# Transposing the inverse row sums amid the scores of the second attention, apart from the value products

## The diff under test

The spreading of the inverse row sums of a group (GpSimd) is done in one piece, ahead of keeping the next group's blocks; two more buffers (`rden_more`) serve it in the first two groups. The transposes leave `weigh` and become `lay_out`, which `places` puts amid the scores; the two products of a pair of turns then follow each other. The waits for the turn two before (`pc_done`) and for the addition of the previous output (`x_added`) move with the transposes; the products wait for ScalarE's copy (`rows_ready`). ScalarE copies at the same places, and VectorE's multiplication waits for the product as well.

```diff
@@ -1485,12 +1485,23 @@
         groups, heads_to, turns_to = softmax.groups, softmax.heads_to, softmax.turns_to
         NG = len(groups)
         TURNS = NH // PER
-        MIDDLE = 5
 
         def halves(g):
 
             turns = range(turns_to[g], turns_to[g + 1]) if 0 <= g < NG else range(0)
             return (turns[:2], turns[2:]) if len(turns) == TURNS else (turns[:0], turns)
+
+        def coming(g):
+
+            return range(heads_to[g + 1], heads_to[g + 2]) if g + 1 < NG else range(0)
+
+        def places(g):
+
+            count = len(coming(g))
+            if halves(g - 1)[0]:
+                return (4, 6, count) if g - 2 in last_of else (2, 5, count - 1)
+            after_y = Y_AFTER + 1 if g - 2 in last_of and len(halves(g - 1)[1]) > 1 else 2
+            return None, None, max(after_y, count - 3) if 1 <= g < NG - 1 else None
 
         last_of = {g: group.i for g, group in enumerate(groups) if g + 1 == NG or groups[g + 1].i != group.i}
 
@@ -1501,6 +1512,7 @@
         spare = G.xnT[:].rearrange("p k b t -> p (k b t)")
         pcT = spare[:, 0:PAIRS * P].rearrange("p (n t) -> p n t", n=PAIRS)
         rden_wide = spare[:, PAIRS * P:PAIRS * P + 2 * PER * KVL].rearrange("p (r u c) -> p r u c", r=2, u=PER)
+        rden_more = G.xn[:, TILES // 2:TILES // 2 + 2].rearrange("p r (u c) -> p r u c", u=PER)
         rden_rows = spare[:, PAIRS * P + 2 * PER * KVL:].rearrange("p (r t) -> p r t", r=2)
         softmax.score = ph.ps("score", [P, BANKS * BLK])
         y = pv[:, 1, 0]
@@ -1518,6 +1530,10 @@
         x_added = ph.sem("x_added")
         run, blocks = softmax.run, softmax.blocks
 
+        def wide(n):
+
+            return (rden_more if n < 2 * TURNS and n % TURNS >= 2 else rden_wide)[:, n % 2]
+
         def kept_to(g):
 
             return 1 + 4 * (g + 1)
@@ -1557,20 +1573,21 @@
                     wait_free(pool, g)
                     n = run(g)
                     if g >= 1:
-                        pool.wait_ge(wide_ready, turns_to[g - 1] + min(2, groups[g - 1].turns))
+                        pool.wait_ge(wide_ready, turns_to[g])
                     for a in range(4):
                         pool.wait_ge(kept, kept_to(g - 1) + a)
                         at = (slice(QUAD * a, QUAD * (a + 1)), slice(a * n, (a + 1) * n))
                         nc.gpsimd.tensor_copy(flatT[g % 2][at], flat[g % 2][at]).then_inc(kept, 1)
 
-                def widen(g, turns):
-
+                def widen(g):
+
+                    pool.wait_ge(kept, kept_to(g))
                     pool.wait_ge(rden_done, g + 1)
-                    for turn in turns:
+                    for turn in range(groups[g].turns):
                         n = turns_to[g] + turn
-                        if n >= 2:
-                            pool.wait_ge(laid_out, n - 1)
-                        nc.gpsimd.tensor_copy(rden_wide[:, n % 2], spread(rden[:, g % 2, PER * turn:PER * (turn + 1)].unsqueeze(2), [P, PER, KVL]))\
+                        if n >= TURNS:
+                            pool.wait_ge(laid_out, n - 3 if n < 2 * TURNS else n - 1)
+                        nc.gpsimd.tensor_copy(wide(n), spread(rden[:, g % 2, PER * turn:PER * (turn + 1)].unsqueeze(2), [P, PER, KVL]))\
                             .then_inc(wide_ready, 1)
 
                 for n in range(NBLOCKS):
@@ -1579,13 +1596,11 @@
                 ins.then_inc(kept, 1)
                 keep(0)
                 for g in range(NG):
-                    pool.wait_ge(kept, kept_to(g))
-                    widen(g, range(min(2, groups[g].turns)))
+                    widen(g)
                     if g + 1 < NG:
                         keep(g + 1)
-                        pool.wait_ge(kept, kept_to(g + 1))
-                    widen(g, range(2, groups[g].turns))
                     if g >= 2 and last_of.get(g - 2, 0) % LANES:
+                        pool.wait_ge(kept, kept_to(min(g + 1, NG - 1)))
                         nx.rstd(pool, last_of[g - 2] // LANES)
                 block.leave(pool, "gpsimd")
                 nx.rstd(pool, NBLOCKS - 1)
@@ -1607,6 +1622,19 @@
                             block.meet(pe, other)
                     softmax.scores(pe, n)
 
+                def lay_out(g, turns):
+
+                    for n in turns:
+                        pe.wait_ge(wide_ready, n + 1)
+                        if n >= 2:
+                            pe.wait_ge(pc_done, n - 1)
+                        if n % TURNS == 1 and groups[g].i:
+                            pe.wait_ge(x_added, groups[g].i)
+                        for pair in range(2):
+                            ins = nc.tensor.transpose(pv[:, n % 2, 1, pair * P:(pair + 1) * P],
+                                                      wide(n)[:, 2 * pair:2 * pair + 2].rearrange("p u c -> p (u c)"), G.ident[:])
+                        ins.then_inc(laid_out, 1)
+
                 def weigh(g, turns):
 
                     i = groups[g].i
@@ -1615,21 +1643,13 @@
                     pe.wait_ge(kept, kept_to(g))
                     for n in turns:
                         turn = n - turns_to[g]
-                        if n >= 2:
-                            pe.wait_ge(pc_done, n - 1)
-                        if n % TURNS == 1 and i:
-                            pe.wait_ge(x_added, i)
+                        pe.wait_ge(rows_ready, n + 1)
                         for t in range(i + 1):
                             for k in range(2):
                                 ins = nc.tensor.matmul(pv[k * KVL:(k + 1) * KVL, n % 2, 0], W.c[:, b, t],
                                                        probsT[:, :, t, PER * turn + k:PER * (turn + 1):2],
                                                        start=(t == 0), stop=(t == i), skip_group_check=True)
                         ins.then_inc(pv_done, 1)
-                        pe.wait_ge(wide_ready, n + 1)
-                        for pair in range(2):
-                            ins = nc.tensor.transpose(pv[:, n % 2, 1, pair * P:(pair + 1) * P],
-                                                      rden_wide[:, n % 2, 2 * pair:2 * pair + 2].rearrange("p u c -> p (u c)"), G.ident[:])
-                        ins.then_inc(laid_out, 1)
 
                 def output(i):
 
@@ -1639,19 +1659,26 @@
                     ins.then_inc(y_done, 1)
 
                 for g in range(NG + 2):
-                    coming = range(heads_to[g + 1], heads_to[g + 2]) if g + 1 < NG else range(0)
-                    for n in coming[:Y_AFTER]:
-                        scores(n)
-                    if g - 2 in last_of:
-                        output(last_of[g - 2])
-                    for n in coming[Y_AFTER:MIDDLE]:
-                        scores(n)
-                    if halves(g - 1)[0]:
-                        weigh(g - 1, halves(g - 1)[0])
-                    for n in coming[MIDDLE:]:
-                        scores(n)
-                    if 1 <= g <= NG:
-                        weigh(g - 1, halves(g - 1)[1])
+                    first, second = halves(g - 1)
+                    first_laid, first_weighed, second_laid = places(g)
+                    count = len(coming(g))
+                    for at in range(count + 1):
+                        if at == min(Y_AFTER, count) and g - 2 in last_of:
+                            output(last_of[g - 2])
+                        if at == first_laid:
+                            lay_out(g - 1, first)
+                        if at == first_weighed:
+                            weigh(g - 1, first)
+                        if at == second_laid:
+                            lay_out(g - 1, second)
+                        if at < count:
+                            scores(coming(g)[at])
+                    if g == NG - 2:
+                        lay_out(g, halves(g)[1])
+                    if second:
+                        weigh(g - 1, second)
+                    if g == NG - 1:
+                        lay_out(g, halves(g)[1])
 
             @block.scalar
             def _(act):
@@ -1670,18 +1697,22 @@
 
                 for n in range(EARLY_HEADS, NH):
                     exponential(0, n)
-                for g in range(NG + 1):
-                    if g + 1 < NG:
-                        for at, n in enumerate(range(heads_to[g + 1], heads_to[g + 2])):
-                            if at == MIDDLE:
-                                for turn in halves(g - 1)[0]:
-                                    lay_rows(turn)
-                            exponential(g + 1, n)
+                for g in range(NG):
+                    first, second = halves(g - 1)
+                    first_laid, first_weighed, second_laid = places(g)
+                    count = len(coming(g))
+                    for at in range(count + 1):
+                        for place, turns in ((first_laid, first), (second_laid, second)):
+                            for turn in turns if at == place else ():
+                                lay_rows(turn)
```

(19 more changed lines are left out.)

## The program it belongs to

```python
c = x @ W_c                                   # 64 wide, shared by all heads
cp = x @ W_cp
q = concat([cp @ W_qc, rope(cp @ W_qr)])      # per head
k = concat([c @ W_kc, rope(x @ W_kr)])
v = c @ W_v                                   # per head, 128 wide
scores = where(causal, -inf, q @ k.T / sqrt(192))
probs = softmax(scores)
out = concat_heads(probs @ v + sparse_part) @ W_o
```

## Where the time went without the edit

| | |
|---|---|
| median of 3 runs (lowest, highest) | 938.55 us (936.73, 1018.8) |
| profiled execution, its time / its span | 939.46 / 937.7 us |
| busy over the span: PE, DVE, ACT, POOL | 876.3, 587.9, 361.1, 265.8 us |
| PE busy in 425 to 625 us (mostly this attention) | 194.5 of 200 us |
| DVE busy in the same stretch | 163.9 of 200 us |
| masked maximum (line 1318), x112 | 91.2 us, mean 827 ns |
| value products (line 1624), x576 | 379 ns median of one, pipelined |
| copy of the transposed sums (line 1669), x32 | median 372 ns |
| multiplication (line 1699), x32 | median 419 ns; 14.5 us idle before, 5 times, ended by the copy of line 1669 |
| waits of PE for transfers in the attention | 5.3 us, nearly all in one wait of 4.8 us |

### Profiler output for the unedited kernel

The page is one execution under the profiler, slowest core; times in us unless marked ns, Lnnn a source line. Parts: engine busy times, 40 slices in busy tenths (PEclk is TensorE's granted clock), DMA queues, the critical chain, the costliest instruction groups (busy, mean ns, idle before and its releaser), DMA issues.

```text
span 937.7 us, 12201 instructions; the slowest of 8 cores (931.8 to 937.7 us)
## 1 busy us (share of the span) xinstructions
PE 876.3 (93%) x4164; PEld 563.7 (60%) x4164; DVE 587.9 (63%) x1329; ACT 361.1 (39%) x755; POOL 265.8 (28%) x354
## 2 busy tenths in 40 slices
PE   5899999999999899979999899997999998999996
PEld 4577777686787454545565555454354376665655
DVE  6663763663616577796869698972352356736685
ACT  1543443433422546564544344531432224332151
POOL 2210320311215255553434334431221320102141
PEclk9999999999999999999999999999999999999999
DMA  8800000000003100044555755654700000000000
GB/s 274 273 1 1 1 2 0 1 1 0 1 1 80 57 0 1 0 102 102 131 148 129 166 131 127 143 122 124 226 1 1 0 1 1 1 1 1 1 1 11
DMA packets 32733, 55.40 MB, mean 59 GB/s; under 512 B 8088, under 2 KB 20640, under 8 KB 32544
## 3 DMA queue, kind: packets, MB, share of 16 engines
q1 hardware_dynamic: 32384, 53.85, 21.9%
q10 hardware_dynamic: 288, 0.79, 0.3%
HBM read 26.04 MB, written 0.26 MB: 28 GB/s over the span
## 4 chain that ended last, share of the span: by engine, by line
PE 68%; DVE 16%; issue 5%; DMA 2%; ACT 2%; PEld 2%; PEldq 2%; SPq 1%; ACTq 0%; POOL 0%; POOLq 0%; DVEq 0%
PE l1a_score L1310 10%; PE l1q_pv L1624 5%; PE l0a_proj L428 5%; PE l0a_y L537 5%; PE l0a_pv L498 4%; PE f2b_hid L2735 3%; PE f1b_hid L1917 3%; PE l0a_score L480 3%; PE l1q_pv L1638 2%; PE f1b_hid L1928 2%; DVE l0a_rope_b L659 2%; DVE l0a_rope_b L660 2%; PE f2b_out L2765 2%; DVE l1a_score L1318 2%; DVE l0a_rope_a L658 2%
## 5 line engine op out<-in xcount | busy, mean ns | idle before, releaser
L1318 DVE CUSTOM_DVE_ANT_0 l1a_score<-l1a_score,l1w_future 128x256 f32<-128x256 f32 (+6 forms) x112 | 91.2, 827 | 30.7 <-PE l1a_score L1310 30.0
L391 POOL TENSOR_SCALAR_AFFINE_SELECT l0a_probs<-l0a_probs 64x256 f32<-64x256 f32 x112 | 48.3, 431 | 175.4 <-ACT l0a_probs L604 160.3
L206 POOL TENSOR_TENSOR g_rstd<-g_veps,g_minus_half 128x2 f32<-128x2 f32 x29 | 20.5, 709 | 199.1 <-DVE g_veps L200 198.4
L1310 PE MATMUL l1a_score<-l1w_kB,l1q_q 128*128 128x512 f32 (+3 forms) x176 | 71.1, 516 | 4.2 <-ACT g_slot L1327 3.1
L1310 PE MATMUL l1a_score<-l1w_kA,l1q_q 128*128 128x512 f32 (+3 forms) x176 | 70.8, 514 | 2.4 <-ACT l1a_probs L1327 2.1
L1327 ACT ACTIVATE l1a_probs<-l1a_score,l1q_neg_max 128x256 f32<-128x256 f32 (+6 forms) x64 | 48.0, 754 | 47.0 <-DVE l1q_neg_max L1318 42.1
L498 PEld LDWEIGHTS l0a_pv<-l0a_v,l0a_probs 128*128 128x128 f32 x480 | 57.0, 192 | 13.6 <-issue 12.1
L498 PE MATMUL l0a_pv<-l0a_v,l0a_probs 128*128 128x129 f32 x480 | 60.6, 279 | 4.5 <-DVE l0a_enc L691 4.5
L1327 ACT ACTIVATE g_slot<-l1a_score,l1q_neg_max 128x384 f32<-128x384 f32 (+5 forms) x48 | 40.6, 847 | 61.2 <-DVE l1q_neg_max L1318 51.9
L428 PE MATMUL l0a_proj<-g_xnT,l0w_q 128*128 128x256 f32 x256 | 59.3, 384 | 2.6 <-DVE l0a_rope_b L660 2.6
L537 PE MATMUL l0a_y<-l0w_o,l0a_encT 128*128 128x256 f32 x256 | 56.6, 379 | 0.0
(11 more groups left out here) (411 smaller groups left out, 1800.1 us busy)
## 6 DMA issues: line engine op xcount, KB each, us to landing
l1w_rot<-l1a_probs SPq DMA_DIRECT2D x42, 128.0 KB, 2.4
l1w_q<-g_slot SPq DMA_DIRECT2D x36, 128.0 KB, 2.4
l1w_q<-g_slot SPq DMA_DIRECT2D x36, 96.0 KB, 2.2
l1w_rot<-l1a_probs SPq DMA_DIRECT2D x36, 96.0 KB, 2.2
l1w_q<-g_slot SPq DMA_DIRECT2D x24, 112.0 KB, 2.3
l1w_rot<-l1a_probs SPq DMA_DIRECT2D x24, 112.0 KB, 2.3
f2w_w<-in_f_w SPq DMA_DIRECT2D x2, 1280.0 KB
l0w_o<-in_L_attn_out_kernel SPq DMA_DIRECT2D x1, 2048.0 KB, 23.1
```

Source lines behind the costliest of these rows:

```text
L391: nc.gpsimd.affine_select(out=part[at, :, at], in_=part[at, :, at], compare_op=ALU.is_ge, fill=0.0, base=0, pattern=[[0, GROUP], [sign, P ...
L1310: ins = self.nc.tensor.matmul(out[:, lo:hi], self.Q.q[:, h // 2, h % 2, i * P:(i + 1) * P], keys[:, 0, lo:hi], start=True, stop=True)
L1318: self.nc.vector.tensor_tensor_reduce(self.scores_of(n), self.scores_of(n), self.W.future[:, SEQ - (n // NH + 1) * P:SEQ], -1.0, FAR, ALU. ...
```

## On the chip

Change in run time: +1.3%.

| | before | after |
|---|---|---|
| median (lowest, highest) | 938.89 us (936.73, 1018.8), 4 runs | 950.5 us (949.44, 953.9), 4 runs |
| ratio | 1 | 1.0128, 95% interval 1.0112 to 1.0145 |
| profiled execution: time / span of the slowest core | 939.46 / 937.7 us | 950.04 / 948.3 us |
| span, mean of the 8 cores | 934.6 us | 943.5 us |
| of it ahead of the second attention | 396.8 us | 397.0 us |

The kernel became 1.3% slower. "The second attention" is here the stretch on PE from its first score of tile 1 to the first transpose of the next part, line 224.

What follows compares the result with a forecast made beforehand. TensorE was taken to bound most of the second attention. Terms: -2 (products together), -0.7 (tail), +1.5 to 3 (addition stalls), part absorbed later, giving -1.2 us: 937.3 us, range 933.5 to 941.

Steps and rivals of the forecast that it cites:

- the strongest case on the other side: Addition stalls of 2 us at all three places move the flips; transfers and clock dips after DMA waits grow: 944 us.
- That nothing but TensorE's gaps would move the time: Second attention: the same 64 transposes, copies and multiplies run, so only what PE gaps lose or gain counts.
- The gain of the products that stand together: Products of one group follow each other: 0.25 us for each of 8 pairs of turns, 2 us less.
- The tail: After the last value product: transposes and copy are already done during the last transfer, 0.7 us less.
- having them earlier helps little: PE gaps near 417 (2.1 us), 421 (1.3) and 464 (1.33) end with a late VectorE multiply; earlier rows help little.
- The stalls for the addition: Transposes wait for the previous output's addition: nearly 2 us near 469, 0.5 us each near 427 and 442; summed as 1.5 to 3.
- Part of it absorbed in later gaps: Part of the summed gains and stalls in the second attention disappears in later PE gaps; no separate size given.
- the long waits for transfers stay: The long DMA waits, 3 us at 524 and 4.8 us at 634, stay.

## Review

### Why the prediction was wrong

The forecast was 937.3 us, 1.2 us less than before and so no change that matters, in a range of 933.5 to 941, with 944 as the strongest case on the other side. Measured: 950.5 us against 938.9, ratio 1.0128 (1.0112 to 1.0145).

The main cause of the outcome: in the eight pairs of turns of tiles 0 to 3 the change makes TensorE, which bounds this stretch, wait for engines that are behind it. Product and transposed sums of a turn lie in one PSUM bank. With the product last, ScalarE's copy and VectorE's addition must both have left the bank before TensorE may go on; with the product first, TensorE ran a product (up to 1.88 us) while those engines answered, and nothing of it waited for the copy of its own turn. With the old order put back in the eight pairs alone the second attention took 249.7 us, against 257.6 with the whole change and 250.3 before. With it put back only in the three pairs that follow an output product it took 252.6 us (5.0 less than with the whole change), and only in the other five 254.1 us (3.5 less).

Point by point:

- **That nothing but TensorE's gaps would move the time, as the same work runs,** held for the attention. PE's idle time in the attention grew by 7.0 us, its length by 7.3.
- **The gain of the products that stand together**, put at 0.25 us a pair, held in size. Before, a pair of turns in tile 3 (32 products) took 4.5 us with its transposes and the turn from scores into it. After, the transposes of two turns at 0.22 us each, the turn into the products and the one out of them at 0.10 us each, and 3.60 us of products make 4.24. I had left out that a single product followed by a score pays 0.10 us for the turn out: a set of 4 scores of tile 7 with 28 products of tile 6 takes 10.46 us instead of 10.42.
- **The tail**, put at 0.7 us, held: from the end of the last value product to the start of the last output product 0.6 us pass instead of 1.3, and the attention's excess falls from 7.8 to 7.3 us there.
- **The step that failed: the waits that the diff adds.** The prediction said of ScalarE's copies only that having them earlier helps little, and priced no wait for them. The diff's line `pe.wait_ge(rows_ready, n + 1)` ahead of each product was the term that I left out. It cost 6.4 us of PE idle in four waits (3.00, 0.80, 1.74, 0.90). I had looked at how long the copy takes (0.37 us), not at where it stands in ScalarE's queue: at the first of these waits behind two exponentials, neither of which had begun when TensorE had finished its fifth score.
- **The stalls for the addition were sized too small.** The place in tile 3 was put at nearly 2 us and measured 1.98. The two others were put at 0.5 us each and measured 1.44 and 0.85. Together 4.3 us instead of 3, of which the forecast of 937.3 us counted only 1.5. Taking only this wait away, by adding ahead of the maximum and the flip, gave 4.5 us of the attention back.
- **"Part of it absorbed in later gaps"** came partly: the waits for the multiplication fell from 5.0 to 1.6 us. Without that the loss would have been larger.
- **That the long waits for transfers stay** held nearly: the last one fell from 4.8 to 2.7 us, and a wait for GpSimd's spreading ahead of it took 1.7 us.
- **The low clock** stood only in my worst case, behind the waits for transfers. It came behind the new waits: the 32 products behind the 1.98 us took 5.3 us on three of eight cores and 3.67 on five (granted clock from 476 to 481 us: 0.66 to 0.68 on the three, 1.00 on the five), and 8 products behind the 3.00 us took 1.25 to 1.98 us on six and 1.08 on two. The slowest core of eight sets the time, so such spread costs more than its mean. The Trainium skill, in "TensorE: Matmul & The Clock Gate", section "What's actually happening", says that the gate judges PE's recent activity in windows that run freely and do not restart with the kernel; by that rule equal stalls may cost different cores differently, and the trace agrees: three cores slow, five not, behind equal stalls.

The alternative would be to keep the order and drop the wait for the copy. It was not tried: TensorE would then write a bank that ScalarE is reading. The Trainium skill, "PSUM — Partial Sum Buffer", section "PSUM bank collisions raise a hardware error", says that two engines on one bank and quadrant at once raise an error, even at different addresses; no run here shows that.

What stays open: the attention accounts for 7.3 of the 11.6 us. The mean of the cores is 1.5 us longer outside of it, and the slowest core stands further from the mean than before (4.8 us instead of 3.1). With all eight pairs put back and the attention 0.6 us shorter than before, the kernel still measured 1.0045 (1.001 to 1.008). That is more than the chance of one execution: the mean span of the cores was 936.2 to 938.8 us in the five executions of that kernel, and 933.8 to 935.7 in the five of the kernel before on the same chip. Part of it can be seen behind the attention, where the same code takes 286.0 to 286.3 us on the cores that keep the full clock. Before, four cores were there and four took 288.7 to 289.3; after, three were there and five took 289.5 to 291.2. From 140 to 150 us behind the attention's end the granted clock is 0.66 on four of eight cores after the change, on three with the eight pairs put back, and on none before; from 160 to 170 us it is 0.83 on two, two and four. What in the remaining changes brings that about, no run shows.

### What to carry to other kernels

When an operation moves ahead of another in a shared PSUM bank, list who must have left the bank before the second one, and price that wait by the place of the releasing instruction in its engine's queue, not by its length. An engine that bounds a stretch and runs ahead of the others needs work of its own between its write and their answer; taking that work away to stand operations together saved 0.25 us a pair here and still lost about 1 us a pair on balance. Where one wait is removed while the other engine is behind, look for the next wait before counting the gain: with two groups of transposes moved earlier, a wait of 3.0 us went, TensorE's idle time stayed at 22.7 us, and the attention became some 2 us longer, at the low clock.

### What the runs showed of the hardware

Where TensorE goes from scores (weights of 128x128) to products (weights of 128x64), and back, about 0.10 us are added each way: the score ahead of a product and the score behind it take 1.18 and 1.19 us from start to start instead of 1.08. The shape of the weights is what differs most; that it is the cause was not tested alone. PE on the slowest core after the change, timeline:

```profile
485.94 1.25 PE L1310 MATMUL l1a_score<-l1w_kA,l1q_q 128*128 128x512 f32 x4
487.02 1.25 PE L1310 MATMUL l1a_score<-l1w_kB,l1q_q 128*128 128x512 f32 x4
488.20 3.67 PE L1649 MATMUL l1q_pv<-l1w_rot,l1w_c 128*64 128x256 f32 x32
491.80 1.35 PE L1310 MATMUL l1a_score<-l1w_kA,l1q_q 128*128 128x512 f32 x4
492.99 1.25 PE L1310 MATMUL l1a_score<-l1w_kB,l1q_q 128*128 128x512 f32 x4
```

The first step is a score behind a score, the second a product behind a score, the last a score behind the first score after the product. A short stall (2 to 3 us) can bring the low clock or not, on cores that run the same program with the same stall: 32 products took 3.67 us on five cores, and 5.29 to 5.36 us on three. From 476 to 481 us the granted clock was 1.00 on the five, the higher of its two levels, and 0.66 to 0.68 on the three, a mixture of both.
